# A decoder layer on one core: the last retention row in a new order, with parts of VectorE's work on ScalarE and GpSimd

**Trace summary.** How to read it: one execution, slowest core, us unless ns; L and a number is a source line. 1 busy time by engine, 2 the same in 40 slices (tenths; PEclk the granted TensorE clock), 3 DMA queues, 4 the chain that set the end, 5 groups by cost and what they waited for, 6 DMA issues and landing times.

```text
span 1405.3 us, 19874 instructions
## 1 busy us (share of the span) xinstructions
PE 1368.6 (97%) x6976; PEld 1123.3 (80%) x6976; DVE 847.9 (60%) x1567; ACT 473.6 (34%) x820; POOL 287.8 (20%) x272
## 2 busy tenths in 40 slices
PE   8999999999999999968999999999999999999998
PEld 6788888888888888847788888888888888888886
DVE  5779787878787887875454345454544444545413
ACT  4415161625243352523322322323223223332321
POOL 3233443444435253412410000000000000000000
PEclk9999999999999999979999999999999999999999
DMA  7113433241414233286603112013031130130100
GB/s 259 26 49 93 125 106 126 76 141 63 150 58 126 82 114 120 79 310 227 177 0 93 39 31 84 17 30 101 5 96 30 30 91 10 40 91 11 49 0 30
DMA packets 177379, 119.03 MB, mean 85 GB/s; under 512 B 128320, under 2 KB 128448, under 8 KB 177344
## 3 DMA queue, kind: packets, MB, share of 16 engines
q1 hardware_dynamic: 177344, 118.57, 28.6%
HBM read 72.40 MB, written 31.46 MB: 74 GB/s over the span
## 4 chain that ended last, share of the span: by engine, by line
PE 88%; DVE 4%; ACT 2%; issue 2%; SPq 2%; DMA 1%; POOL 1%; POOLq 0%; DVEq 0%
PE pup L1592 8%; PE pup L1594 8%; PE pup L1593 8%; PE pdn L1592 8%; PE pdn L1594 8%; PE pdn L1593 8%; PE acc L804 4%; PE acc L805 4%; PE acc L806 4%; PE pas L804 4%; PE pas L806 3%; PE pas L805 3%; PE psc L911 2%; PE pret L804 2%; PE pret L806 2%; PE pret L805 2%
## 5 line engine op out<-in xcount | busy, mean ns | idle before, releaser
L1738 DVE TENSOR_TENSOR hid_l<-hid,hid_h 128x512 fp32r<-128x512 f32 x120 | 83.9, 699 | 325.8 <-ACT hid_h L1690 325.6
L1689 ACT ACTIVATE hid<-pup,bup_s 128x512 f32<-128x512 f32 x128 | 88.2, 689 | 491.5 <-PE pup L1594 491.5
L1592 PE MATMUL pup<-x_h,w_h 128*128 128x512 f32 x512 | 204.2, 399 | 0.0
L1594 PE MATMUL pup<-x_l,w_h 128*128 128x512 f32 x512 | 202.4, 395 | 0.0
L1593 PE MATMUL pup<-x_h,w_l 128*128 128x512 f32 x512 | 200.5, 392 | 0.0
L1592 PE MATMUL pdn<-wd,hid_h 128*128 128x512 f32 x480 | 189.1, 394 | 3.6 <-DVE hid_l L1738 3.6
L1594 PE MATMUL pdn<-wd,hid_h 128*128 128x512 f32 x480 | 188.8, 393 | 0.0
L1593 PE MATMUL pdn<-wd,hid_l 128*128 128x512 f32 x480 | 188.6, 393 | 0.0
L1594 PEld LDWEIGHTS pup<-x_l,w_h 128*128 128x128 f32 x512 | 96.8, 189 | 22.6
L1593 PEld LDWEIGHTS pup<-x_h,w_l 128*128 128x128 f32 x512 | 97.0, 190 | 21.3
L1246 DVE RECIPROCAL sc_T<-sc_T 128x512 f32<-128x512 f32 x32 | 107.1, 3347 | 10.6 <-ACT sc_T L1129 10.5
(11 more groups left out here) (223 smaller groups left out, 2617.9 us busy)
## 6 DMA issues: line engine op xcount, KB each, us to landing
w_scratch<-pc_hl SPq DMA_DIRECT2D x28, 512.0 KB, 3.6
x_l<-x_blocks SPq DMA_DIRECT2D x224, 64.0 KB, 2.1
x_tok<-in_x SPq DMA_DIRECT2D x8, 1024.0 KB, 5.4
x_scratch<-x_tok SPq DMA_DIRECT2D x8, 1024.0 KB, 10.5
x_raw<-x_scratch SPq DMA_DIRECT2D x8, 1024.0 KB, 5.7
out<-z_out SPq DMA_DIRECT2D x30, 256.0 KB, 2.0
pc_w<-in_ss SPq DMA_DIRECT2D x56, 128.0 KB, 3.0
pc_q<-in_qs SPq DMA_DIRECT2D x28, 256.0 KB, 2.8
```

The lines of the kernel that those rows point to most:

```text
L1592: nc.tensor.matmul(dst, lh, rh, start=first, stop=False)
L1594: return nc.tensor.matmul(dst, lh, rl, start=False, stop=last)
L1689: nc.scalar.activation(hid[:, f % 2, :], pup[f % 2][:, :], ACT.Relu, bias=bup_s[:, f:f + 1])
L1738: return nc.vector.tensor_tensor(dst, a, hi.bitcast(F32), ALU.subtract)
```

**Old kernel.**

| | us |
|---|---|
| time, median of 3 | 1409.63 (1409.39 to 1410.15) |
| the profiled execution, its own time | 1407.06 |
| its span in the profile | 1405.3 |
| TensorE busy | 1368.6 (97%) |
| VectorE busy | 847.9 (60%) |
| ScalarE busy | 473.6 (34%) |
| GpSimd busy | 287.8 (20%) |

**Computes.**

```python
def msr(x):                                    # retention, 8 heads of 64
    q, k, v = split(x @ wqkv.T); q, k = xpos_rotary(q, k)
    ret = ((q @ k.T) * decay) @ v              # causal, per head
    ret = (ret - mean) / sqrt(var + 1e-5) * gn_weight + gn_bias   # per row and head, over tokens and features
    g = x @ wg.T
    return g * tanh(softplus(g)) * merge_heads(ret) @ wo.T

def xattn(x, ctx, mask):                       # 64 context tokens
    p = softmax(where(mask, x @ ctx.T / sqrt(512), -1e30))
    return where(any(mask), p @ ctx, 0)

def ffn(x):                                    # 512 -> 2048 -> 512, 4-bit weights with a rank-16 addition
    h = relu(x @ w_up + b_up + x @ up_a @ up_b)
    return h @ w_down + b_down + h @ down_a @ down_b

x = layernorm(x + msr(x)); x = layernorm(x + xattn(x, ctx, mask)); x = layernorm(x + ffn(x))
```

**Modification.** In the pass before the last row (b = 6), the context of row 0 is loaded before the last stock turn, `x1` is transposed in pairs between the output projections into the `pas` banks, the first scores of row 7 come before the fourth output chunk, and the layer norm of row 6 moves into the last row. In the last row the lists of all engines have a new order: the low parts of the context go to GpSimd; the high part of the gated output of pairs 0 to 2 goes to ScalarE; the masks of heads 6 and 7 become a ScalarE copy and a GpSimd product; the output projection is taken apart by pairs into four banks, three pairs of two chunks before the fourth pair is there; the additions and statistics of the cross-attention come before the fourth pair's gate. In the feed-forward, the first relu of row 0 stands ahead of the layer norm of the last `x1`, and the fourth tail product moves from f = 8 to f = 12.

```diff
-    def normalise(self, act, b):
+    def normalise(self, act, b, chunks=range(NC)):
         act.wait_ge(self.lnrs_done, b + 1)
-        for c in range(NC):
+        for c in chunks:
             last = self.nc.scalar.activation(self.x_tok[:, c, :], self.x_tok[:, c, :], ACT.Identity,
                                              bias=self.ln_nb[:, c:c + 1], scale=self.ln_rs[:, c:c + 1])
-        last.then_inc(self.x1_done, 1)
+        if c == NC - 1:
+            last.then_inc(self.x1_done, 1)
 class Memory:
...
     def context_lo(self, dve, r, link):
+        self.context_mask(dve, r, link)
+        self.context_rest(dve, self.nc.vector, r)
+    def context_rest(self, eng, ops, r):
+        eng.wait_ge(self.ctxt_hi, r + 1)
+        ops.tensor_tensor(self.ctx_hl[:, :, 1, :], self.ctx_T[:, :, :], self.ctx_hl[:, :, 0, :].bitcast(F32),
+                          ALU.subtract).then_inc(self.ctxt_lo, 1)
+        eng.wait_ge(self.ctxh_done, r + 1)
+        ops.tensor_tensor(self.ctx_l[:, :], self.ctx_s[:, :], self.ctx_h[:, :].bitcast(F32),
+                          ALU.subtract).then_inc(self.ctxl_done, 1)
...
+        last_out = [pret[0], pas[0], pret[0], pret[1]]
...
                     for i in range(NP):
+                        if not more and i == NP - 1:
+                            context_ahead()
                         turn(i)
...
+                    if not more:
+                        weights_ahead()
...
+            def out_pairs(b, c, pairs):
+                ts = slice(c * P, (c + 1) * P)
+                for p in pairs:
+                    last = split3(last_out[c][:, :], y_h[:, p, ts], y_l[:, p, ts], wo_h[:, p, :], wo_l[:, p, :],
+                                  p == 0, p == NP - 1)
+                if NP - 1 in pairs:
+                    last.then_inc(o_done, 1)
             def last_row(b):
                 def stats(p):
...
-                pe.wait_ge(s_read, (NC - 1) * B)
-                memory.transpose_x1(pe, 0, 0)
-                memory.transpose_x1(pe, 0, 1)
+                scores(b, 1)
                 retention(b, 0)
-                memory.transpose_x1(pe, 0, 2)
-                memory.transpose_x1(pe, 0, 3)
-                scores(b, 1)
+                memory.scores(pe, 0)
                 stats(0)
+                scores(b, 2)
                 retention(b, 1)
-                memory.scores(pe, 0)
-                scores(b, 2)
+                memory.transpose_scores(pe, 0)
+                scores(b, 3)
                 stats(1)
                 retention(b, 2)
-                memory.transpose_scores(pe, 0)
-                scores(b, 3)
+                memory.transpose_probs(pe, 0)
                 stats(2)
                 retention(b, 3)
-                memory.transpose_probs(pe, 0)
-                stats(3)
                 for c in range(NC):
                     memory.read_memory(pe, 0, c)
-                for c in range(NC - 1):
-                    project_out(b, c)
+                stats(3)
+                pe.wait_ge(y_done, NP * b + NP - 1)
+                out_pairs(b, 0, range(NP - 1))
+                pe.wait_ge(pas_read, pass_base(b) + NP - 1)
+                out_pairs(b, 1, range(NP - 1))
+                pe.wait_ge(y_done, NP * (b + 1))
+                out_pairs(b, 0, (NP - 1,))
+                out_pairs(b, 1, (NP - 1,))
                 memory.transpose_x2(pe, 0, 0)
                 memory.transpose_x2(pe, 0, 1)
-                project_out(b, NC - 1)
+                pe.wait_ge(o_read, NC * b + 1)
+                out_pairs(b, 2, range(NP))
                 memory.transpose_x2(pe, 0, 2)
                 memory.transpose_x2(pe, 0, 3)
+                out_pairs(b, 3, range(NP))
             def part(b, ret, proj, more):
...
                         project_out(b, c)
-                        if proj and c == 2:
+                        if proj and more and c == 2:
+                            stage("L", 3)
+                        if not more and c == 3:
+                            pe.wait_ge(memory.t1_hi, NK)
+                            pe.wait_ge(memory.t1_lo, NK)
                             stage("L", 3)
...
                         chunk_state(b + 1, c, pass_base(b) + order.index(("V", 3)) + 1)
-                if proj:
+                    if ret and not more and c < 2:
+                        if c == 0:
+                            pe.wait_ge(pas_read, pass_base(b) + order.index(("L", 2)) + 1)
+                        memory.transpose_x1(pe, 0, 2 * c, pas[0])
+                        memory.transpose_x1(pe, 0, 2 * c + 1, pas[1])
+                    if ret and not more and c == 2:
+                        scores(b + 1, 0)
+                if more:
                     scores(b + 1, 0)
...
+            def gate_hi(p):
+                act.wait_ge(mul_done, p + 1)
+                nc.scalar.activation(y_h[:, p, :], y_t[:, p % 2, :], ACT.Copy).then_inc(yhi_done, 1)
+            def raw_scores(b, h):
+                act.wait_ge(sc_done, NH * b + h + 1)
+                act.wait_ge(r_done, NP * b + (h - 4) // 2 + 1)
+                nc.scalar.activation(sc_T[:, h % 4, :, :], psc[h % 2][:, :, :], ACT.Copy).then_inc(raw_done, 1)
             def read_stats(b, p, bank):
...
                 def stats(p):
...
-                memory.x1_hi(act, 0, 0)
-                memory.x1_hi(act, 0, 1)
-                sh.normalise(act, b - 1)
-                memory.x1_hi(act, 0, 2)
-                memory.x1_hi(act, 0, 3)
+                memory.context_hi(act, 0)
+                memory.read_scores(act, 0)
                 stats(0)
+                sh.normalise(act, b - 1, (0, 1))
                 norm_pair(b, 0)
-                memory.context_hi(act, 0)
+                sh.normalise(act, b - 1, (2, 3))
+                memory.exponentials(act, 0)
                 stats(1)
+                gate_hi(0)
+                raw_scores(b, 6)
+                raw_scores(b, 7)
                 norm_pair(b, 1)
+                memory.probs_hi(act, 0)
+                stats(2)
+                gate_hi(1)
+                norm_pair(b, 2)
                 stock.hi(act, NB - 1, NP - 1)
-                memory.read_scores(act, 0)
-                stats(2)
-                norm_pair(b, 2)
-                memory.exponentials(act, 0)
-                memory.probs_hi(act, 0)
                 stats(3)
+                gate_hi(2)
                 norm_pair(b, 3)
...
                         nc.scalar.activation(x_h[:, k, :], x_raw[:, k, :], ACT.Copy).then_inc(xs_hi, 1)
+                else:
+                    for k in range(NK):
+                        memory.x1_hi(act, 0, k, pas[k % 2])
                 if ret:
...
                 sub(y_l[:, p, :], y, y_h[:, p, :]).then_inc(y_done, 1)
+            def gate_mul(b, p):
+                dve.wait_ge(aff_done, NP * b + p + 1)
+                if p == 0:
+                    dve.wait_ge(gate_done, NP * (b + 1))
+                y = y_t[:, p % 2, :]
+                nc.vector.tensor_tensor(y, y, gate[:, p, :], ALU.mult).then_inc(mul_done, 1)
+            def gate_lo(p):
+                dve.wait_ge(yhi_done, p + 1)
+                sub(y_l[:, p, :], y_t[:, p % 2, :], y_h[:, p, :]).then_inc(y_done, 1)
             def finish_gate(b, p, link):
...
                     dve.wait_ge(xtok_in, 16 * (b + 1))
-                nc.vector.tensor_tensor(x_tok[:, c, :], pret[c % 2][:, :], x_tok[:, c, :],
-                                        ALU.add).then_inc(o_read, 1)
...
             def last_row(b, link, st):
...
-                memory.x1_lo(dve, 0, 0)
-                memory.x1_lo(dve, 0, 1)
+                memory.context_mask(dve, 0, mlink)
+                masked(1)
+                layer_norm(b - 1, link)
                 pair_moments(b, 0, link)
-                masked(1)
                 pair_variance(b, 0, link, st(0))
-                memory.x1_lo(dve, 0, 2)
-                memory.x1_lo(dve, 0, 3)
+                masked(2)
                 pair_affine(b, 0, link)
+                memory.softmax_shift(dve, 0, mlink)
                 pair_moments(b, 1, link)
-                memory.context_lo(dve, 0, mlink)
-                gated(b, 0, link)
-                masked(2)
+                gate_mul(b, 0)
                 pair_variance(b, 1, link, st(1))
+                gate_lo(0)
                 pair_affine(b, 1, link)
+                memory.softmax_sum(dve, 0)
                 pair_moments(b, 2, link)
-                gated(b, 1, link)
-                masked(3)
+                memory.probs_lo(dve, 0)
+                gate_mul(b, 1)
                 pair_variance(b, 2, link, st(2))
-                memory.softmax_shift(dve, 0, mlink)
+                gate_lo(1)
                 pair_affine(b, 2, link)
-                pair_moments(b, 3, link)
-                memory.softmax_sum(dve, 0)
-                gated(b, 2, link)
-                pair_variance(b, 3, link, st(3))
-                memory.probs_lo(dve, 0)
```

(128 more changed lines are left out.)

**After the run.** New time over old: 0.9947, so faster.

The changed kernel takes 1402.57 us (median of 5, 1399.05 to 1404.28) against 1409.39 us (5 runs) before: ratio 0.9947, 95% interval 0.993 to 0.9965. It is 6.8 us faster, less than half of the 15.5 us that were forecast, and 1.1 us above the upper end of the range. The profiled execution took 1399.87 us, 2.7 us less than the median; its span is 1398.1 us.

What follows compares the result with a forecast made beforehand. VectorE's order, not TensorE, was taken to set the last retention row's end. Terms of 7, 5 and 4.5 us summed to 16.5 us, of which 15.5 were kept: 1394 us, likely between 1388 and 1401.5.

Steps and rivals of the forecast that it cites:

- The first term: Last retention row: VectorE's list reaches the last y_l 3 us earlier, output chunks done in advance save 4 us; together 7 us.
- The second term: First feed-forward row: relu ahead of the normalisation removes the 3.6 us wait and about 1.4 us of half-clock matmuls; 5 us.
- The third term: First feed-forward row: last tail product at f = 12 removes 2.8 us and most of the slow clock following; 4.5 us.
- The danger that was named: Behind the last row: x_tok lands 15 us or more late, delaying output chunks and down weights; 1413 us, slower 0.02.

**Why the prediction was wrong.**

The direction and the places were right, the size was not: 15.5 us were forecast and 6.8 us measured.

**The main cause.** Three terms were added up: the new last row (7 us), the first relu of the feed-forward ahead of the layer norm (5 us) and the fourth tail product moved from block f = 8 to f = 12 of the 16 blocks of hidden features (4.5 us; the tail is the last four pieces of the feed-forward weights, rebuilt during the first feed-forward row). The sum took it that TensorE's other inputs in that row are there in time. The first down-projection does come 8.2 us earlier in the traces (648.6 against 656.8 us), but the store of the last x1 landed only 3.9 us earlier: the last row moves it, the order of the relu doesn't (the store is issued 68.9 us behind the 3400th matmul, and 68.7 us with the relu put back). GpSimd adds a bias into the tile that the store reads, so it began when the store had landed, at 657.6 us, and took 5.0 us; the split of the second tail piece, which TensorE needs at f = 4, stands behind it. TensorE waits 3.6 us for it, and the granted clock is 0.86 from 660 to 670 us. VectorE transposes the next x1 only at 673.3 us, 5 us after its load landed (668.2), behind a low part of the hidden tile that comes from the held-up matmuls. Its scaling of the fourth tail piece waits 3.2 us for a load, with the low part of the next x1 behind it; TensorE waits 2.4 us before the scores of row 1. With the bias addition on VectorE and that scaling at f = 9, all else as in the change, both waits are gone and the kernel took 1392.7 us, 8.8 us less than the change on the same chip (1401.5 us).

**The first term, the last row, 7 us.** Right in its place, about 2 us too large. With the last row alone the kernel took 1404.0 us, 4.7 us less than the kernel before beside it; in the traces of before and the change the work up to the first up-projection is 5.8 us shorter (4.4 us in the timeline and 1.4 us by which that execution began later). It is made up otherwise than forecast. The last low part of the gated output comes 1.2 us earlier, not 3, and only 0.1 us earlier in two other traces of the same last row. Two one-column instructions on VectorE ahead of it took 1.2 us each while GpSimd ran the masks given to it, 2.1 us more than elsewhere in that row; that this is what is missing wasn't tested. Behind it the output chunks done in advance bring 4.6 us against the forecast 4.

**The second term, the relu, 5 us.** Right where it stands, wrong in the end. The wait of 3.6 us for the low part of the hidden tile (hid_l) is gone, with the slow clock behind it, 3.4 to 5.2 us by the matmul count. But with the relu put behind the norm again the kernel took 1403.3 us, only 0.8 us more than the change: what it frees comes back as the wait for the split.

**The third term, the tail, 4.5 us.** This is the step that failed, with its being added to the second. It took the removed wait of 2.8 us and the slow clock behind it as gained, and put the waits for the next-latest inputs of that row at nothing. In the traces the stretch from the first feed-forward row to the second became 2.5 to 3.2 us longer (165.1 to 167.6 and 168.3) instead of 4.5 us shorter. Relu and tail together, forecast at 9.5 us, brought 1.4 us by the medians (1404.0 with the last row alone, 1402.6 with all). With the tail as before the kernel took 1402.9 us; by its trace the move shortens this stretch by 2.4 to 3.1 us, which the medians don't show. The scaling of the moved piece stayed at f = 7, ahead of the low part that the scores need. That the time was there to be had shows in the kernel with the addition on VectorE and the scaling at f = 9: from the 3400th to the 4500th matmul it is 15.6 us shorter than before (253.4 to 237.8), and its median is 16.0 us less than the kernel before beside it (1408.7 to 1392.7), near the forecast sum, but with two moves that the change doesn't have.

**The danger that was named**, a late load of x_tok (the input that the residual adds), is there but small: the first residual waits 1.5 us for it, 0.8 us before, and no wait of TensorE follows from it. The suspicion was of the right kind, a transfer that doesn't move along, and of the wrong transfer.

What stays open: with the order changed alone (bias addition behind the tail on GpSimd, scaling at f = 9) the kernel took 1397.7 us, while its trace is next to that of the change in this stretch. How much of the 8.8 us is the scaling's and how much the addition's wasn't tried; by the estimate from the load's landing at 688.9 us, a wait of some 3 us would be back without the scaling's move.

**What to carry to other kernels.**

When several terms bring the bounding engine forward in front of a stage, add them up and move that stage's other inputs by what their own chain allows, not by the same sum: each input that moves less becomes a wait, and a wait that was hidden by the removed one counts from then on. Where an in-order engine waits for a transfer, look at what stands behind that wait in its list; here moving 5.0 us of GpSimd's work to VectorE (and one scaling to a later place) was worth more than the whole change, 8.8 us against 6.8. When an operation is moved later, move what prepares it on the in-order engines as well.

**What the runs showed of the hardware.**

Work given from VectorE to GpSimd can come back as waiting on VectorE. VectorE's and GpSimd's timelines in the last row of the changed kernel:

```profile
613.67 1.23 DVE L1284 SCALAR_TENSOR_TENSOR ab<-ab,gn_s 128x1 f32<-128x1 f32 x1
614.93 1.19 DVE L1285 TENSOR_TENSOR ab<-ab,hm 128x1 f32<-128x1 f32 x1
616.15 0.16 DVE L1286 SCALAR_TENSOR_TENSOR ab_b<-gn_s,ab 128x1 f32<-128x1 f32 x1
```
```profile
613.59 2.51 POOL L1518 TENSOR_TENSOR sc_T<-sc_T,cst 128x512 f32<-128x512 f32 x2
```

The first two end when the two GpSimd products end, at about 614.9 and 616.1 us. In the three other pairs of this row the same instructions took 0.15 to 0.19 us. So two masks of 0.69 us each taken off VectorE cost it 2.1 us here. The same is seen in the earlier rows, in the kernel before too, beside another GpSimd product:

```profile
81.90 0.15 DVE L1284 SCALAR_TENSOR_TENSOR ab<-ab,gn_s 128x1 f32<-128x1 f32 x1
82.08 1.28 DVE L1285 TENSOR_TENSOR ab<-ab,hm 128x1 f32<-128x1 f32 x1
```
```profile
82.06 1.28 POOL L1493 TENSOR_TENSOR rot_a<-rot_a,rot_b 128x512 f32<-128x512 f32 x1 [1.41 <-DVE qk_tok L1266]
```

In the changed kernel 23 of the 64 runs of these two instructions took 1.19 to 1.29 us, each with a GpSimd product of 128x512 beside it that ends within 0.02 us of it; the other 41 took 0.15 to 0.19 us, and none has such a product beside it. The Trainium skill, "SBUF — State Buffer", section "SBUF: two separate sides", states that GpSimd and a VectorE instruction with two SBUF inputs share a port pair as an exclusive lock, held for the whole instruction. The trace agrees, by these 23 and 41; no run here moved the masks back to test it.

An addition of 128x512 took 1.29 us on GpSimd and 0.68 us at best on VectorE, a ratio of 1.9; beside GpSimd's split, VectorE's four took 4.6 us in all, little less than GpSimd's 5.0 us, but left GpSimd free. The Trainium skill, "GPSIMD Engine Reference", section "Performance versus the Vector engine", gives 1.96 for a larger addition of the same kind.

The opening, which is the same code in all these kernels, ended between 53.2 and 57.3 us at the 200th matmul, a spread of 4 us, while the last 565 us agreed within 0.4 us. The clock is another source: the same piece behind the last y_l took 8.8 us at a granted clock of 1.00 and 10.5 us at 0.84. Single times of such a kernel differ by that before a change has acted; a difference of 1 us between medians of a few runs says little, and marks inside the trace say more.
